# Two gated layers on one core: order by token quarter and engine against order by batch, with scores in split fp16 or in fp32

## The edit

Layer 0: all score blocks are fp32 products, and GpSimd's splits are gone. The component products stand in front of the first value products, and the picks of the spline tables (`pick_rows`) behind the second ones. Spline and normalisation of the feed-forward branch are done for each batch, with scale and shift on VectorE (two instructions a tile) in place of GpSimd. ScalarE's silu of batch 0 stands behind the copy of one `A` tile, that of batch 1 behind all of them. Layer 1: keys, values, chunk products and chunk scores of batch 0 stand ahead of the input of batch 1 on TensorE and VectorE; the slot products (`slot_tokens`), which the gather of the experts' rows needs, stand behind the chunk outputs of quarter 1; the keys and queries of quarter 3 stand ahead of the experts, and the chunk outputs of quarters 2 and 3 between and behind them. The load of the experts' `w1` no longer waits for the last scores, as its buffer is no longer lent out.

```diff
 # order of PSUM banks
-    0: [..., "xn2T0", "xn2T2", "QT0", "b1T", "QT1",
+    0: [..., "xn2T0", "QT0", "xn2T2", "QT1", "b1T",
-    1: [..., "xn2T1", "xn2T3", "KT0", "KT1", "vtok3", "KT2", "xgT0", "h0", "h2", "KT3", "h4", "h6", "s2_1"],
+    1: [..., "xn2T1", "KT0", "xn2T3", "KT1", "vtok3", "KT2", "KT3", "xgT0", "h0", "h2", "h4", "h6", "s2_1"],
...
 # SyncE
-            for j in (TB - 2, TB - 1):
-                filled(sp, f"S{NB - 1}.1.{j}")
             sp.dma_start(w1[:, :, :], L1_ffn_w1.rearrange("e d f -> d e f")).then_inc(moe_in, 16)
 # GpSimd
-            for q in range(NQ):
-                moved(pool, f"xnT{q}")
-                split(xn_hi[:, cols(q)], xn_lo[:, cols(q)], xnT[:, cols(q)], xn_split)
-                if q:
-                    moved(pool, f"pT{q}")
-                    split(p_hi[:, cols(q)], p_lo[:, cols(q)], pT[:, cols(q)], p_split)
...
                 inv_sqrt(rstd[:, ts], mv[:, ts, 1], TB)
-                pool.wait_ge(yhat_ready, b + 1)
-                link(pool.tensor_tensor(y[:, ts, :], y[:, ts, :], bc(gamma[:, :].unsqueeze(1), [P, TB, D]), ALU.mult))
-                pool.tensor_tensor(y[:, ts, :], y[:, ts, :], bc(beta[:, :].unsqueeze(1), [P, TB, D]), ALU.add)\
-                    .then_inc(yaff_ready, 1)
 # ScalarE
             attention_exps(0, 1)
+            attention_copy(1)
...
+            attention_exps(1, 0)
             act.wait_ge(negent_ready, 1)
             act.activation(nexp[:, :], negent[:, :], ACT.Exp, scale=-1.0).then_inc(nexp_ready, 1)
-            attention_copy(1)
-            attention_exps(1, 0)
             attention_exps(1, 1)
-            ffn_silu(0)
-            attention_copy(2)
-            ffn_silu(1)
+            attention_copy(2, range(1))
+            ffn_silu(0)
+            attention_copy(2, range(1, QT))
             normalize2(0)
             attention_copy(3, range(2))
             normalize2(1)
             attention_copy(3, range(2, QT))
+            ffn_silu(1)
...
             value_copies(0)
+            spread(0)
             transposed_copy(2)
             transposed_copy(3)
+            value_spread(0)
             act.wait_ge(lg_ready, 1)
             act.activation(small[:, 1, :], small[:, 0, :], ACT.Exp).then_inc(lgexp_ready, 1)
-            spread(0)
-            value_spread(0)
+            spread(1)
...
-            spread(1)
             value_spread(1)
             output_copy(0)
             value_copies(1)
+            spread(2)
+            value_spread(2)
+            output_copy(1)
             # copies of idxT0, idxT1
-            spread(2)
-            value_spread(2)
-            output_copy(1)
+            spread(3)
             for e in range(4):
                 hidden_gelu(e)
-            spread(3)
             value_spread(3)
 # TensorE: scores
-                    if (b, h) == (0, 0):
-                        done(pe.matmul(ob[:, :], xnT[:, keys], pT[:, queries], start=True, stop=True), name)
-                    else:
...
-                        pe.matmul(ob[:, :], xn_hi[:, keys], p_lo[:, queries], start=True, stop=False)
-                        pe.matmul(ob[:, :], xn_hi[:, keys], p_hi[:, queries], start=False, stop=False)
-                        done(pe.matmul(ob[:, :], xn_lo[:, keys], p_hi[:, queries], start=False, stop=True), name)
+                    done(pe.matmul(ob[:, :], xnT[:, keys], pT[:, queries], start=True, stop=True), name)
 # TensorE: order
             scores(0, 0)
+            for t in range(NT):
+                component(t)
...
             values(0, 0)
-            scores(0, 1, two_components)
+            scores(0, 1)
+            values(0, 1)
             pick_rows()
-            values(0, 1)
...
             token_values(0)
-            layer1_input(1)
-            keys_and_logits(1)
             chunk_keys_queries(0)
             # chunk_product(0, c)
+            chunk_scores(0)
+            layer1_input(1)
+            keys_and_logits(1)
+            chunk_keys_queries(1)
             count_experts()
-            for k in range(QT):
-                tile_scores(0, k)
-            chunk_keys_queries(1)
-            outputs_and_scores(0)
+            chunk_outputs(0)
+            chunk_scores(1)
             token_values(1)
-            slot_tokens()
-            slot_columns()
             chunk_keys_queries(2)
             # chunk_product(1, c)
-            outputs_and_scores(1)
+            chunk_outputs(1)
+            slot_tokens()
+            chunk_scores(2)
+            slot_columns()
+            chunk_keys_queries(3)
             slot_rows()
             # expert_hidden(0..3)
-            chunk_keys_queries(3)
-            # expert_out(0..3), with norm_means(0) ahead of the third
+            norm_means(0)
+            for k in range(QT):
+                tile_outputs(2, k)
+                expert_out(k)
             # expert_hidden(4..7)
             norm_devs(0)
             for k in range(QT):
-                tile_outputs(2, k)
+                tile_scores(3, k)
                 expert_out(4 + k)
-            for k in range(QT):
-                tile_scores(3, k)
-            for k in range(QT):
-                tile_outputs(3, k)
             # project(0), project(1)
+            chunk_outputs(3)
 # VectorE: scale and shift of a batch
-                dve.wait_ge(rstd_ready, n)
-                for t in tr:
-                    ins = dve.tensor_scalar(y[:, t, :], y[:, t, :], mv[:, t, 0:1], rstd[:, t:t + 1], ALU.subtract, ALU.mult)
-                ins.then_inc(yhat_ready, 1)
+            def ffn_affine(b, n):
+                tr = range(TB * b, TB * b + TB)
+                for t in tr:
+                    ins = dve.scalar_tensor_tensor(out=y[:, t, :], in0=y[:, t, :], scalar=mv[:, t, 0:1], in1=gamma[:, :],
+                                                   op0=ALU.subtract, op1=ALU.mult)
+                link(ins)
+                dve.wait_ge(rstd_ready, n)
+                for t in tr:
+                    ins = dve.scalar_tensor_tensor(out=y[:, t, :], in0=y[:, t, :], scalar=rstd[:, t:t + 1], in1=beta[:, :],
+                                                   op0=ALU.mult, op1=ALU.add)
+                ins.then_inc(yaff_ready, 1)
 # VectorE: order (new)
+            spline(0)
+            affine = [ffn_stats(0)]
+            spline(1)
+            ffn_affine(0, affine[0])
+            affine.append(ffn_stats(1))
...
+            residual(0)
+            residual(1)
+            ffn_affine(1, affine[1])
+            second = [residual(2)]
+            decayed_keys(0)
             chunk_queries(0)
+            second.append(residual(3))
+            for q in (2, 3):
+                normalize2(q, second[q - 2])
             # chunk_product(0, c)
             chunk_states(0)
+            chunk_decays(0)
+            decayed_keys(1)
+            routing()
+            chunk_queries(1)
             dispatch_positions()
-            chunk_decays(0)
-            chunk_queries(1)
             slot_masks()
             chunk_decays(1)
-            slot_indices()
             chunk_queries(2)
             # chunk_product(1, c)
+            chunk_states(1)
+            slot_indices()
+            chunk_decays(2)
+            chunk_queries(3)
+            norm_begin(0)
             gather_copies()
```

More of the change, by code:

```diff
@@ L23 @@
 EPS = 1e-5
-PSCALE = 2.0 ** 15
 NTILES, TPC = 64, 8
@@ L192, in kernel_program @@
         g_tok = picked_room[:, 0:NT * D].rearrange("p (t d) -> p t d", t=NT)
-        parts = w1[:, :, :].rearrange("p e f -> p (e f)").bitcast(F16).rearrange("p (k n) -> p k n", k=4)
-        xn_hi, xn_lo, p_hi, p_lo = (parts[:, k, :] for k in range(4))
         ident_in = sem("ident_in")
@@ L265, in kernel_program @@
         turns = {
-            0: ["xnT0", "xnT2", "oneT0", "oneT2"] + [f"S1.{h}.{j}" for h in range(2) for j in (2, 6)] + ["xn2T0", "xn2T2", "QT0", "b1T", "QT1",
+            0: ["xnT0", "xnT2", "oneT0", "oneT2"] + [f"S1.{h}.{j}" for h in range(2) for j in (2, 6)] + ["xn2T0", "QT0", "xn2T2", "QT1", "b1T",
                 "QT2", "QT3", "eo0", "eo1", "eo2", "eo3"],
-            1: ["xnT1", "xnT3", "pT0", "pT2", "wT", "oneT1", "oneT3"] + [f"S1.{h}.{j}" for h in range(2) for j in (3, 7)] + ["xn2T1", "xn2T3", "KT0", "KT1", "vtok3", "KT2",
-                "xgT0", "h0", "h2", "KT3", "h4", "h6", "s2_1"],
+            1: ["xnT1", "xnT3", "pT0", "pT2", "wT", "oneT1", "oneT3"] + [f"S1.{h}.{j}" for h in range(2) for j in (3, 7)] + ["xn2T1", "KT0", "xn2T3", "KT1", "vtok3", "KT2",
+                "KT3", "xgT0", "h0", "h2", "h4", "h6", "s2_1"],
             6: ["sc0", "sc2", "h0_0", "h0_2", "comp"] + [f"pick{i}" for i in range(0, NT // 2, 2)]
@@ L272, in kernel_program @@
             7: ["sigT", "sc1", "sc3", "h0_1", "h0_3"] + [f"pick{i}" for i in range(1, NT // 2, 2)]
-               + ["vtok0", "ktok1.0", "tot", "y0", "vtok2", "idxT1", "y1", "y2", "y3"],
+               + ["vtok0", "ktok1.0", "tot", "y0", "vtok2", "y1", "idxT1", "y2", "y3"],
         }
```

(127 more changed lines are left out.)

15 lines of the change are left out of this document (removed).

## The computation

```python
x = L0_attn_x                                   # (2, 1024, 128)
xn = layernorm(x)
# layer 0: attention by KL divergence; one of 64 small spline networks per token
p = softmax(xn); logp = log(p)
kl = sum(p * logp)[:, :, None] - einsum('bid,bjd->bij', p, logp)
s = einsum('bij,bjd->bid', softmax(-kl), xn)
tile_idx = argmax(tile gates within the argmax cluster)
comp = tanh(gelu(xn @ w1 + b1) @ w2 + b2)       # two numbers per token
mag = sum(relu(comp @ W1[tile_idx] + B1[tile_idx]) * W2[tile_idx]) + B2[tile_idx]
y = layernorm(xn + mag * directions[tile_idx] * scale) * gamma + beta
x = x + s * silu(y)
# layer 1: retention with 16 heads, group norm; 8 experts with a capacity of 80 tokens
xn = layernorm(x)
q, k, v = xn @ Wq.T, xn @ Wk.T, xn @ Wv.T
r = (q k^T * decay) v                           # causal, per head, along the 1024 tokens
s = groupnorm(r over time and head) @ Wo.T
e = argmax(xn @ gate_w + gate_b); drop tokens beyond 80 per expert
f = prob[e] * (gelu(xn @ w1[e] + b1[e]) @ w2[e] + b2[e])
out = x + s * silu(f)
```

## The kernel as it stood

| what | before |
|---|---|
| time, median of 3 runs | 224.06 us (223.31 to 226.6) |
| the profiled execution | 225.54 us, span 223.6 us |
| granted TensorE clock, mean | 0.907 |
| busy: PE / PEld / DVE / ACT / POOL | 177.2 / 143.2 / 150.8 / 111.9 / 69.7 us |
| chain that ended last, by engine | PE 46%, DVE 19%, ACT 15%, POOL 8%, issue 8%, DMA 2% |

### Its profile

The page is one execution under the profiler, slowest core; times in us unless marked ns, Lnnn a source line. Parts: engine busy times, 40 slices in busy tenths (PEclk is TensorE's granted clock), DMA queues, the critical chain, the costliest instruction groups (busy, mean ns, idle before and its releaser), DMA issues.

```text
span 223.6 us, 5922 instructions
## 1 busy us (share of the span) xinstructions
PE 177.2 (79%) x2466; PEld 143.2 (64%) x2466; DVE 150.8 (67%) x438; ACT 111.9 (50%) x226; POOL 69.7 (31%) x76
## 2 busy tenths in 40 slices
PE   0288889999999999809949897898689778899750
PEld 0187323975689459809937786865578477789650
DVE  3884799899679684997686899935204558047275
ACT  2252887435361896134234979736940599322100
POOL 1448471910300395824093000004710000805110
PEclk9999999999999999965997879999659998599985
DMA  5739900000000007202011000000100000100336
GB/s 131 252 105 269 300 1 0 4 0 0 3 0 3 1 0 274 104 0 77 17 50 50 3 3 3 3 0 16 38 21 0 0 0 3 32 3 19 96 111 186
DMA packets 16314, 12.17 MB, mean 54 GB/s; under 512 B 2480, under 2 KB 13776, under 8 KB 16288
## 3 DMA queue, kind: packets, MB, share of 16 engines
q1 hardware_dynamic: 15216, 11.09, 16.4%
q0 software_dynamic: 512, 0.66, 1.1%
q10 hardware_dynamic: 560, 0.05, 0.2%
HBM read 8.33 MB, written 3.47 MB: 53 GB/s over the span
## 4 chain that ended last, share of the span: by engine, by line
PE 46%; DVE 19%; ACT 15%; POOL 8%; issue 8%; DMA 2%; SPq 0%; POOLq 0%; DVEq 0%; ACTq 0%
PE bank L843 6%; PE bank L731 6%; ACT xn L608 4%; PE bank L676 3%; PE bank L826 3%; PE bank L665 3%; PE bank L865 3%; PE bank L711 3%; POOL rstd L384 2%; PE bank L833 2%; PE bank L745 2%; DMA x<-in_L_attn_x 2%; DVE s L1183 2%; PE bank L891 2%; ACT xn L594 2%
## 5 line engine op out<-in xcount | busy, mean ns | idle before, releaser
L731 PE MATMUL bank<-xn,ebuf 128*128 128x129 f32 x256 | 32.3, 291 | 6.7 <-ACT s L517 6.7
L731 PEld LDWEIGHTS bank<-xn,ebuf 128*128 128x128 f32 x256 | 31.8, 206 | 7.3 <-ACT s L517 6.9
L510 ACT ACTIVATE ebuf<-bank,nlse 128x512 f32<-128x512 f32 x32 | 21.2, 687 | 6.9 <-PE bank L718 5.0
L449 POOL DMA_INDIRECT rows_g<-ebuf,idx_store x8 | 7.5, 933 | 36.7 <-ACT ebuf L614 34.9
L442 POOL DMA_INDIRECT ebuf<-rows_xn,idx_load x8 | 7.5, 938 | 35.9 <-DVE idx_store L1305 33.7
L383 POOL TENSOR_SCALAR veps<-mv 128x4 f32<-128x4 f32 (+1 forms) x10 | 2.9, 290 | 36.1 <-DVE mv L1025 30.5
L665 PE MATMUL bank<-cst,xn 128*128 128x128 f32 x36 | 7.3, 345 | 7.9 <-DVE xn L1031 4.1
L517 ACT ACTIVATE s<-bank 128x129 f32<-128x129 f32 x16 | 4.3, 274 | 17.3 <-PE bank L731 17.3
L936 PE MATMUL bank<-w,ebuf 128*80 128x128 f32 x64 | 9.9, 312 | 3.3 <-DVE ebuf L1356 1.5
L384 POOL TENSOR_TENSOR rstd<-veps,neghalf 128x4 f32<-128x4 f32 (+1 forms) x10 | 11.6, 1165 | 0.8
L936 PEld LDWEIGHTS bank<-w,ebuf 128*80 128x80 f32 x64 | 8.4, 174 | 4.6 <-DVE ebuf L1356 1.7
(11 more groups left out here) (231 smaller groups left out, 473.2 us busy)
## 6 DMA issues: line engine op xcount, KB each, us to landing
w<-in_L_ffn_w SPq DMA_DIRECT2D x1, 2048.0 KB, 8.2
x<-in_L_attn_x SPq DMA_DIRECT2D x4, 256.0 KB, 5.0
rows_g<-zeros SPq DMA_DIRECT2D x1, 1024.0 KB, 12.3
rows_xn<-xn SPq DMA_DIRECT2D x4, 256.0 KB, 2.3
picked_room<-rows_g SPq DMA_DIRECT2D x4, 256.0 KB, 4.1
cst<-in_consts SPq DMA_DIRECT2D x1, 772.5 KB, 6.9
out<-x SPq DMA_DIRECT2D x3, 256.0 KB, 2.3
b2r<-in_L_ffn_b SPq DMA_DIRECT2D x1, 320.0 KB, 3.2
```

Source lines behind the costliest of these rows:

```text
L510: act.activation(ebuf[:, half % 2, j, :], psum(f"S{b}.{h}.{j}")[:, :], ACT.Exp, bias=nlse[:, TB * b + j:TB * b + j + 1], scale=1.0 / PSCAL ...
L731: ins = pe.matmul(ob[:, 0:D + 1], ebuf[:, half % 2, j, P * i:P * i + P], xn[:, TB * b + j, :], start=(j == 0), stop=(j == TB - 1))
```

## Timing with the edit

New time over old: 1.0793, so slower.

The changed kernel took 243.12 us (median of 4 runs, 241.19 to 246.11), against 225.33 us for the kernel before in the same runs (223.31 to 227.94): a ratio of 1.0793, with a 95% interval of 1.0607 to 1.0979. The span of the profiled execution went from 223.6 to 239.3 us.

The account below looks back on a forecast made before the run. TensorE, busy almost without pause between 40 and 90 us, was taken to bound the kernel there. Terms: -1.5 attention, -3 layer 1's start, +4 and -4 around experts, about 1.5 from overlap: 218 us, 220 with unseen wait; range 211 to 230.

Parts of the forecast that it names:

- attention, to its last value product: Layer 0: fp32 scores cost time, but the 6.75 us wait should go; attention ends 0 to 3 us earlier, summed as -1.5.
- start of layer 1, to the values of batch 1: Layer 1: batch 0 starts before batch 1's residual is done, ScalarE's spreading some 8 us earlier; only 2 to 4 us kept.
- to the take-up of the experts' rows: Layer 1: slot products move to about 155 us, the gather follows, and the experts' rows come some 4 us later.
- work done ahead: Behind the experts' rows: about 4 us shorter, as keys, queries and spreading of quarter 3 are done by then.
- fuller overlap: At the end of the kernel: about 1.5 us gained.
- The step that failed: Layer 1: 4.45 us of slot products move from 146.39 to about 155 us, making the experts' rows some 4 us later.
- My rival: At the experts: gather ends near 178 us, TensorE idles and its clock falls, 230 us; no own chance, slower overall 0.23.
- The fp32 scores: Layer 0 attention: twenty-four score blocks in fp32 add 5 to 8 us, estimated.
- the wait for ScalarE's silu: Layer 0: TensorE waits 6.75 us before the last value products for copies held up by ScalarE's silu; this should go.

## Afterwards

### Why the prediction was wrong

I forecast 220 us (211 to 230); the time was 243.12 us. The two traces, cut at the same marks, set each step of the sum against what came (us; from the start of the score products that stand on the chain of waits):

| stage | forecast | after less before |
|---|---|---|
| ahead of these score products | 0 | -2.3 |
| attention, to its last value product | -1.5 | -3.2 (75.5 to 72.3) |
| start of layer 1, to the values of batch 1 | -3 | +6.2 (36.7 to 42.9) |
| to the take-up of the experts' rows | +4 | +14.0 (26.2 to 40.2) |
| behind it: -4 for work done ahead, -1.5 for fuller overlap | -5.5 | +1.0 (53.0 to 54.0) |
| sum | -6 | +15.7 |

**The step that failed: the slot products.** The prediction let these 4.45 us of products, moved behind the chunk outputs of quarter 1, start at about 155 us and the experts' rows come 4 us later. They started at 162.30 us instead of 146.39, and the rows were taken up at 185.32 us instead of 170.59, 14.7 us later. TensorE waited 10.68 us for the gather and then ran its hidden products at half clock. This is the main cause of the measured outcome: with only the slot products moved late, the kernel before went from 226.13 to 242.60 us (1.0791, interval 1.0682 to 1.0901), as much as the whole change; and with only the slot products put back, the changed kernel fell from 243.12 to 231.67 us (from 1.0793 to 1.0224 of the kernel before).

The trace of the kernel before held what was needed. Its chain of waits shows the stage between the old and the new place: from the keys and queries of quarter 2 to the point where the chunk outputs of quarter 1 give way to the chunk scores.

```profile
151.88 1.91 PE bank L833 x4
...
165.03 1.15 PE bank L843 x4
```

That is 13.2 us, with waits in between, some of it at half clock. Added to 146.39 us it is 159.5 us, not 155. The prediction doesn't say where its 155 comes from. It equals 159.5 less the 4.5 us that the stages ahead were to give; if that is how it was made, these count twice, as the sum takes them off by themselves. Then I overlooked that the chunk scores of quarter 2 now stand between the slot products and the transposes that make indices of them. The 20.9 us by which the first gather is late add up from rows: 15.9 us later start, 1.8 us for the slot products at a lower clock (6.25 against 4.45 us), 3.2 us for the chunk scores of quarter 2 in between (TensorE's transposes start 3.77 us after the slot products instead of 0.59). Of those 20.9 us the old order could absorb a part, as its rows had landed before TensorE wanted them.

**Wait or place?** With the gather replaced by a plain load that waits for no slots, the changed kernel took 237.06 us, 6.1 us less; with the slot products put back it took 11.4 us less. So by the times the wait for the rows is about half of what the place of the slot products costs; by the traces, from the values of batch 1 to the hidden products, it is 6.9 of 10.2 us. Of the rest 1.3 us is VectorE, whose slot indices and decays now stand ahead of its copy of the rows. What remains isn't taken apart. A wait of 1.75 us for ScalarE ahead of the experts is no part of it: it is there with the slot products late and put back alike.

**My rival had the mechanism but not the size.** I named a gather that ends near 178 us with an idle TensorE and a falling clock, at 230 us. It ended at 185.3 us, and 243 us came of it.

**Attention: about right.** The forecast was 1.5 us earlier. Its last value product ended 5.5 us earlier, but 2.3 us of that is luck: the score products started at 29.89 us instead of 32.15, and in the traces of all runs this start lies between 30.97 and 32.15 us with the old layer 0 and between 29.89 and 32.55 us with the new. From there to the last value product it took 75.5 and 74.6 us in the two runs with the old layer 0, and 72.3 to 73.9 us in the six with the new, so 0.7 to 3.2 us were gained. The fp32 scores cost what I took for them: batch 1 needs 13.93 us for sixteen blocks. But the wait for ScalarE's silu was worth more than its 6.75 us: the sixteen products behind it ran at a lowered clock, 6.68 us, and take 3.85 us now. A wait on TensorE has to be priced with the slow products behind it.

**The start of layer 1: wrong.** I kept 3 us of gain; instead this stage got 6.2 us longer. It took 36.7 and 36.5 us in the two runs with the old layer 0, and 42.8 to 43.5 us in the six with the new one, whichever order layer 1 had. ScalarE's row on the changed timeline shows where:

```profile
126.89 1.09 ACT L538 ACTIVATE xnT<-bank 128x512 f32<-128x512 f32 x2 [11.92 <-PE bank L639]
```

ScalarE stood idle for 11.92 us ahead of the copies of batch 1's transposed input, which TensorE made only after the chunk scores of quarter 0; and its value spread, which needs nothing of batch 1, stood behind those copies. From there to the values of batch 1 ScalarE's spreading carries the chain, as it did before. With the new layer 0 and the old order of layer 1 the kernel took 233.25 us (ratio 1.0332, interval 1.0192 to 1.0473), so layer 0's new order isn't a gain by itself: the input of the last quarter started 13.7 us after the last value product and not 9.0, VectorE having the scale and shift of batch 1 to do first.

**The gain behind the experts' rows, 4 us and 1.5 us of fuller overlap: not there.** From the rows to the end it took 53.0 us before (170.59 to 223.6) and 54.0 us after (185.32 to 239.3). The sixteen hidden products of the first four experts took 7.10 us at half clock; with the slot products and the keys of quarter 3 put back the clock held, and they took 3.77 us. That is 3.3 of the 6.5 us by which the forecast missed here. The clock fell at about 180 us, while TensorE was waiting for the gather. The Trainium skill, in "TensorE: Matmul & The Clock Gate" (Part 1, on the clock gate), states that "the default state is throttled, and activity releases the throttle"; by that an idle wait costs the products behind it too. The trace of the change agrees: 0.99 from 170 to 180 us, and 0.50 from 180 to 200 us behind the wait of 10.68 us. But the long wait isn't shown to be the cause of the fall: with the slot products put back the wait was 1.75 us, and the hidden products took 7.08 us all the same.

**What stays open.** With the slot products back, a loss of 2.2% (0.4 to 4.1%) remains. With the keys of quarter 3 also back it was 1.3% (0.6 to 2.0%), which is not told apart from the former. That this rest is layer 0 and the start of layer 1 fits the marks (6.2 us lost at the start of layer 1 against 0.7 to 3.2 us gained in attention), but no run isolates it. Whether half clock alone costs 3 us of the whole time wasn't settled either: eleven fp32 products that nobody uses, put into the wait, moved the fall of the clock but didn't prevent it, and its runs lay between 239.83 and 249.18 us.

### What to carry to other kernels

When independent work is moved in front of something that starts a long chain over other engines and a DMA, add up that chain from its first link on the timeline, with the waits inside it, and not the busy time of the engine on which the order was changed. Here 4.45 us of products on TensorE were the head of a chain of index copies, a gather of eight issues of 0.94 us and its landing, and delaying the head cost 16.5 us when done alone. Work that frees time early was worth nothing here, since the next engine that carries the chain couldn't start early too; look at what stands ahead of it in that engine's own order.

### What the runs showed of the hardware that was not expected

TensorE's clock fell behind a wait of only 1.17 us: with its long wait filled by 9.60 us of fp32 products, the granted clock held at 1.00 until 188 us and was 0.50 from 190 to 198 us, while the hidden products ran almost without a gap. It also fell where TensorE had no wait at all. The stretches of the changed kernel below (busy us and instructions of PE, PEld, DVE, ACT and POOL, then the granted clock, the share of DMA, GB/s) begin while sixteen fp32 products of two columns each are running, 3.66 us without a gap from 35.68 us, and go on behind them.

```profile
38.00:40.00 2.00, 2.00 (x19) 1.99 (x19) 0.00 (x0) 0.03 (x1) 0.59 (x1) 0.98 0.00 0
40.00:42.00 2.00, 1.95 (x10) 1.58 (x9) 0.35 (x2) 1.62 (x4) 1.21 (x1) 0.50 0.00 0
42.00:44.00 2.00, 2.00 (x14) 2.00 (x13) 1.93 (x3) 0.74 (x2) 0.00 (x0) 0.66 0.02 4
```

TensorE counts as busy throughout, and yet the clock is at 0.50 from 40 to 42 us. In the run with the plain load in place of the gather the same products ran from 36.49 to 41.50 us, and the clock was 0.63 from 38 to 40 us, before they were over. In the kernel before, with the same small products scattered between score blocks, the clock stayed at 1.00 from 40 to 60 us. So a TensorE that the profile shows as busy did not mean, in these traces, that the clock held.
